# Adjacency counts in halves with a third half beside every fourth group, larger product rooms, and the last output chunks finished one by one

**Profile.** How to read it: one execution, slowest core, us unless ns; L and a number is a source line. 1 busy time by engine, 2 the same in 40 slices (tenths; PEclk the granted TensorE clock), 3 DMA queues, 4 the chain that set the end, 5 groups by cost and what they waited for, 6 DMA issues and landing times.

```text
span 568.1 us, 15671 instructions
## 1 busy us (share of the span) xinstructions
PE 473.3 (83%) x4912; PEld 384.3 (68%) x4912; DVE 443.3 (78%) x1717; ACT 327.1 (58%) x817; POOL 395.0 (70%) x423
## 2 busy tenths in 40 slices
PE   1387899888788888899878899889889889999894
PEld 0355677666576676687766677767667778777794
DVE  4499899898688768779778778887788886898462
ACT  1076677676466656556656556656566555665353
POOL 6777777777777777777777777777777777776000
PEclk9999999999698979888999888989999979999898
DMA  7623333333323333223333323333232332322022
GB/s 247 165 70 85 88 96 85 91 95 78 92 76 86 84 81 84 80 78 89 87 86 80 90 78 81 86 82 88 78 95 74 87 87 71 96 79 63 1 59 58
DMA packets 74341, 49.07 MB, mean 86 GB/s; under 512 B 53474, under 2 KB 67229, under 8 KB 74125
## 3 DMA queue, kind: packets, MB, share of 16 engines
q0 software_dynamic: 13312, 27.23, 17.1%
q1 hardware_dynamic: 60941, 20.77, 14.8%
HBM read 36.12 MB, written 1.60 MB: 66 GB/s over the span
## 4 chain that ended last, share of the span: by engine, by line
POOL 60%; issue 21%; PE 11%; DVE 3%; ACT 2%; DMA 1%; SPq 1%; POOLq 0%; DVEq 0%; ACTq 0%
POOL work L835 47%; POOL AT L835 13%; PE ps L870 7%; PE ps L927 1%; ACT AT L1083 1%; PE ps L943 1%; SPq L828 1%; PE ps L649 1%; DMA work<-in_x,idx 1%; DVE work L1019 1%; PE ps L914 0%; ACT rT L641 0%; PE ps L631 0%; DVE work L1053 0%; DVE work L1009 0%
## 5 line engine op out<-in xcount | busy, mean ns | idle before, releaser
L835 POOL DMA_INDIRECT work<-in_x,idx x336 | 318.4, 948 | 103.7 <-issue 101.5
L1083 ACT CAST AT<-ps 128x350 f32 x416 | 196.8, 473 | 69.4 <-ACT AT L1083 32.9
L943 PE MATMUL ps<-work 128*128 128x350 f16 x584 | 145.2, 325 | 21.4 <-ACT AT L1083 12.8
L1019 DVE TENSOR_SCALAR work<-ps,work 128x350 f16<-128x350 f16 x416 | 136.7, 393 | 1.1 <-issue 1.1
L870 PE MATMUL ps<-AT 128*128 128x128 bf16 (+1 forms) x1575 | 118.0, 229 | 0.4 <-DVE AT L722 0.4
L870 PEld LDWEIGHTS ps<-AT 128*128 128x128 f16 (+1 forms) x1575 | 101.1, 103 | 3.4 <-DVE AT L722 0.6
L914 PE MATMUL ps<-wc,work 99*128 99x128 bf16 x872 | 72.1, 232 | 31.8 <-DVE work L1053 15.1
L927 PE MATMUL ps<-work 128*128 128x39 f32 x672 | 92.1, 287 | 7.3 <-issue 5.9
L927 PEld LDWEIGHTS ps<-work 128*128 128x128 f32 x672 | 84.7, 198 | 18.2 <-issue 14.6
L1053 DVE TENSOR_TENSOR work<-ps,work 128x512 f32<-128x512 f32 x83 | 57.2, 689 | 49.2 <-DMA work<-in_x,idx 46.4
L835 POOL DMA_INDIRECT AT<-in_x,idx x80 | 75.5, 944 | 24.4 <-issue 24.1
(11 more groups left out here) (122 smaller groups left out, 432.3 us busy)
## 6 DMA issues: line engine op xcount, KB each, us to landing
work<-work SPq DMA_DIRECT2D x312, 32.0 KB
work<-in_x,idx POOLq DMA_INDIRECT x336, 2.4
work<-in_efT SPq DMA_DIRECT2D x52, 64.0 KB
hT<-in_xT SPq DMA_DIRECT2D x1, 1600.0 KB, 10.3
xb<-in_x SPq DMA_DIRECT2D x25, 64.0 KB
out<-work SPq DMA_DIRECT2D x6, 256.0 KB
AT<-in_x,idx POOLq DMA_INDIRECT x80
AT<-in_rows SPq DMA_DIRECT2D x1, 512.0 KB, 3.9
```

The costliest lines, as they stand in the source:

```text
L835: pool.indirect_dma_start(gathered_tile(u, j)[0:n, :], None, x, bass.IndirectOffsetOnAxis(idx[0:n, t:t + 1], 0))\
L943: mm = nc.tensor.matmul(psA[j % 2], own[j], mv[:, u % 2, j, :], start=True, stop=False, skip_group_check=True)
L1019: nc.vector.tensor_scalar(mv[:, k, j, :], iota_ps[:, 0:CCOLS], m_key[:, t:t + 1], None, ALU.is_equal).then_inc(mv_done, 1)
L1083: nc.scalar.copy(AT[:, :, bass.ds(base[j], CWIN)], psA[j % 2].rearrange("p (a w) -> p a w", w=CWIN)).then_inc(copied, 1)
```

**Old kernel.**

| what | value |
|---|---|
| median of 3 runs | 571.32 us |
| the profiled execution, its own time | 569.88 us |
| its span in the profile | 568.1 us |
| PE, PEld busy | 473.3, 384.3 us |
| DVE, ACT, POOL busy | 443.3, 327.1, 395.0 us |
| mean granted TensorE clock | 0.939 of full speed |
| gathers, first and last start | 416 of them; 3.46 us, 523.0 us |
| last product matmul ends | 560.15 us |
| last ScalarE write of output rows ends | 563.33 us |

**Reference program.**

```python
# 3125 nodes of 128 features, 53125 edges sorted by dst, fp32
e      = (edge_feat @ We1 + be1) @ We2 + be2
msg    = relu(e + x[src])
pooled = segment_sum(msg, dst, 3125)
h      = (1.0 + eps) * x + pooled
h      = relu(bn(h @ Wm1 + bm1)) @ Wm2 + bm2
x1     = layernorm(x + bn(h))
out1   = einsum('nd,od->no', x1, W1) + b1
aggr   = segment_sum(x1[src], dst, 3125)
out    = layernorm(x1 + out1 + einsum('nd,od->no', aggr, W2) + b2)
```

**Change tried.** Counts are now issued, written and copied by halves of a group (two tiles). The slots of groups 8, 12, ..., 84 (twenty of them) take a third half, so that the counts run ahead of the groups and are complete in slot 93. From the slot after that, the pairs of output chunks 5 and 6 are put straight into their final PSUM banks (HELD). ROOMS and LEAST of the plan differ, a node block's pipeline has one slot more (READY 4), with its last steps moved earlier or later within a slot. The repeats of matmuls stay, only not for counts in a slot with a third half. The output chunks come in the order 5, 0, 1, 2, 3, 4, 6; the last three no longer have one chunk's reciprocal and shift behind the next chunk's moments, and VectorE writes two of the four blocks of the sixth.

```diff
-READY = 3
+READY = 4
-LEAST = 12
+LEAST = 8
-EXTRA_FROM, EXTRA_EACH, EXTRAS = 8, 4, 0
+EXTRA_FROM, EXTRA_EACH, EXTRAS = 8,4,20
 def counted_in():
-    found, at = [], 0
+    halves = [(v, h) for v in range(GROUPS) for h in range(2)]
+    found = []
     for u in range(GROUPS):
...
+        extra = EXTRA_FROM <= u < EXTRA_FROM + EXTRAS * EXTRA_EACH and (u - EXTRA_FROM) % EXTRA_EACH == 0
+        found.append(halves[:2 + extra])
+        del halves[:2 + extra]
     return found
-HELD = ()
-ROOMS = [(20, 15), (45, 18), (60, 24), (80, 30)]
+HELD = (5, 6)
+ROOMS = [(20, 15), (60, 24), (76, 30), (93, 48)]
...
-        tiles = GROUP * len(COUNTED[u])
+        tiles = 2 * len(COUNTED[u])
-        if lacking > GEDGES:
+        if lacking > GEDGES and tiles == GROUP:
             counts[u] = 1
...
+        def node_act_end(act, u):
+            for q in at_slot(u, 3):
+                node_mid(act, q)
...
         def node_dve_begin(dve, u):
+            for q in at_slot(u, 4):
+                node_lo(dve, q)
+
+        def node_dve_early(dve, u):
             for q in at_slot(u, 3):
-                node_lo(dve, q)
+                node_rest(dve, q)
+                node_res(dve, q)
...
             for u in range(GROUPS):
-                for v in COUNTED[u][:1]:
-                    counts(v, (0, 1), 1 + COUNTS_AGAIN[u])
+                for v, h in COUNTED[u][:1]:
+                    counts(v, h, 1 + COUNTS_AGAIN[u])
                 if u:
                     sums(u - 1)
-                for v in COUNTED[u][:1]:
-                    counts(v, (2, 3), 1 + COUNTS_AGAIN[u])
+                for v, h in COUNTED[u][1:2]:
+                    counts(v, h, 1 + COUNTS_AGAIN[u])
                 fill(FILLERS[u][:begun(u)])
                 node_pe_counts(pe, u)
+                for v, h in COUNTED[u][2:]:
+                    counts(v, h, 1 + COUNTS_AGAIN[u])
...
-            def one_hots(v):
+            def one_hots(v, h):
...
-                nc.vector.tensor_tensor(mvc[:, k, :, :],
...
+                t = v * GROUP + 2 * h
+                nc.vector.tensor_tensor(mvc[:, k, 2 * h:2 * h + 2, :],
...
-        ORDER = [0, 1, 2, 3, 4, 5, 6]
-        HELD_EARLY = (0, 1, 5, 6)
+        ORDER = [5, 0, 1, 2, 3, 4, 6]
+        HELD_EARLY = (5, 0, 1, 6, 3)
...
+        WHOLE = CHUNKS - 2
+        BY_DVE = 2
+
         def outputs_dve(dve):
-            for i in range(CHUNKS):
+            for i in range(WHOLE):
                 output_front(dve, i)
                 if i:
                     output_back(dve, i - 1)
-            output_back(dve, CHUNKS - 1)
+            output_back(dve, WHOLE - 1)
+            for i in range(WHOLE, CHUNKS):
+                output_front(dve, i)
+                output_back(dve, i)
+            c = ORDER[WHOLE]
+            dve.wait_ge(f_shift, WHOLE + 1)
+            for b in range(BY_DVE, len(zones(c))):
+                d = zones(c)[b]
+                ins = nc.vector.tensor_scalar(fin[c][:, b, :], rows_of(d, d + 1), rstd[:, WHOLE % 2, b:b + 1],
+                                              shift[:, WHOLE % 2, b:b + 1], ALU.mult, ALU.add)
+            ins.then_inc(fin_half, 1)
```

More of the change, by code:

```diff
@@ L85 @@
 FILL = 36
-LEAST = 12
+LEAST = 8
 LATER = 4
-EXTRA_FROM, EXTRA_EACH, EXTRAS = 8, 4, 0
+EXTRA_FROM, EXTRA_EACH, EXTRAS = 8,4,20
 def counted_in():
-    found, at = [], 0
+    halves = [(v, h) for v in range(GROUPS) for h in range(2)]
+    found = []
     for u in range(GROUPS):
-        n = 2 if u >= EXTRA_FROM and (u - EXTRA_FROM) % EXTRA_EACH == 0 and u < EXTRA_FROM + EXTRAS * EXTRA_EACH else 1
-        found.append(list(range(at, min(at + n, GROUPS))))
-        at = min(at + n, GROUPS)
+        extra = EXTRA_FROM <= u < EXTRA_FROM + EXTRAS * EXTRA_EACH and (u - EXTRA_FROM) % EXTRA_EACH == 0
+        found.append(halves[:2 + extra])
+        del halves[:2 + extra]
     return found
 COUNTED = counted_in()
-COUNT_SLOT = {v: u for u, vs in enumerate(COUNTED) for v in vs}
+COUNT_SLOT = {v: u for u, halves in enumerate(COUNTED) for v, _ in halves}
 HOLD_FROM = COUNT_SLOT[GROUPS - 1] + 1
-HELD = ()
-ROOMS = [(20, 15), (45, 18), (60, 24), (80, 30)]
+HELD = (5, 6)
+ROOMS = [(20, 15), (60, 24), (76, 30), (93, 48)]
 def room_of(u):
@@ L456, in gnn_kernel @@
         fin_done = sem("fin_done")
+        fin_half = sem("fin_half")
         stored = sem("stored")
@@ L755, in node_pe_end @@
                 node_z(pe, q)
-        def node_act_begin(act, u):
-            for q in at_slot(u, 3):
-                node_mid(act, q)
         def node_act_relu(act, u):
@@ L773, in node_dve_begin, with node_dve_late @@
         def node_dve_begin(dve, u):
+            for q in at_slot(u, 4):
+                node_lo(dve, q)
+        def node_dve_early(dve, u):
             for q in at_slot(u, 3):
-                node_lo(dve, q)
-        def node_dve_hots(dve, u):
+                node_rest(dve, q)
+                node_res(dve, q)
+        def node_dve_late(dve, u):
             for q in at_slot(u, 1):
@@ L781, in node_dve_end @@
         def node_dve_end(dve, u):
-            for q in at_slot(u, 2):
-                node_rest(dve, q)
-                node_res(dve, q)
             for q in at_slot(u, 1):
@@ L929, in sums, with counts @@
                 mm.then_inc(p_done, 1)
[L931 to L938, removed]
+            def counts(v, h, times):
+                own = [ob[:, v % 2, j, :] for j in range(GROUP - 1)] + [ob_last[:, v % BUFS, :]]
+                ahead = [ob_last[:, (v - 1) % BUFS, :]] + own[:-1]
+                pe.wait_ge(ob_done, 2 * v + h + 1)
+                pe.wait_ge(mvc_done, 2 * v + h + 1)
+                for j in (2 * h, 2 * h + 1):
+                    t = v * GROUP + j
                     if t >= 2:
@@ L942, in counts @@
                     for _ in range(times):
-                        mm = nc.tensor.matmul(psA[j % 2], own[j], mv[:, u % 2, j, :], start=True, stop=False,
+                        mm = nc.tensor.matmul(psA[j % 2], own[j], mv[:, v % 2, j, :], start=True, stop=False,
                                               skip_group_check=True)
@@ L947, in counts @@
                     nc.tensor.matmul(psA[j % 2].rearrange("p (a w) -> p a w", w=CWIN)[:, :, 0], ahead[j],
-                                     mvc[:, u % 2, j, :], start=False, stop=True, skip_group_check=True)\
+                                     mvc[:, v % 2, j, :], start=False, stop=True, skip_group_check=True)\
                         .then_inc(a_done, 1)
@@ L1001, in edges_dve @@
         def edges_dve(dve):
-            def one_hots(v):
-                k = v % 2
+            def one_hots(v, h):
+                k, tiles = v % 2, range(2 * h, 2 * h + 2)
                 if v >= 2:
-                    dve.wait_ge(a_done, GROUP * (v - 1))
-                for j in range(GROUP):
+                    dve.wait_ge(a_done, GROUP * (v - 1) - 1 + h)
+                for j in tiles:
                     own = ob[:, k, j, :] if j < GROUP - 1 else ob_last[:, v % BUFS, :]
@@ L1010, in one_hots @@
                 ins.then_inc(ob_done, 1)
-                nc.vector.tensor_tensor(mvc[:, k, :, :],
[L1012 to L1015, removed]
+                t = v * GROUP + 2 * h
+                nc.vector.tensor_tensor(mvc[:, k, 2 * h:2 * h + 2, :],
+                                        iota_ps[:, 0:BLOCKS].unsqueeze(1).to_broadcast([P, 2, BLOCKS]),
+                                        c_key[:, t:t + 2].unsqueeze(2).to_broadcast([P, 2, BLOCKS]),
+                                        ALU.is_equal).then_inc(mvc_done, 1)
+                for j in tiles:
                     t = v * GROUP + j
@@ L1041, in edges_dve @@
             pieces = norms_dve(dve)
-            for v in COUNTED[0]:
-                one_hots(v)
+            for v, h in COUNTED[0]:
+                one_hots(v, h)
             windows(0)
@@ L1060, in edges_dve @@
                 if u + 1 < GROUPS:
-                    for v in COUNTED[u + 1][:1]:
-                        one_hots(v)
-                node_dve_hots(dve, u)
+                    for v, h in COUNTED[u + 1][:2]:
+                        one_hots(v, h)
+                node_dve_early(dve, u)
                 if 0 < u < GROUPS - 1:
@@ L1071, in edges_dve @@
                     pieces[u]()
+                node_dve_late(dve, u)
+                if u + 1 < GROUPS:
+                    for v, h in COUNTED[u + 1][2:]:
+                        one_hots(v, h)
                 evict(dve, u)
@@ L1076, in edges_act, with copy_counts @@
         def edges_act(act):
-            def copy_counts(u, of, base):
-                for j in of:
-                    t = u * GROUP + j
+            def copy_counts(v, h, base):
+                for j in (2 * h, 2 * h + 1):
+                    t = v * GROUP + j
                     act.wait_ge(a_done, t + 1)
@@ L1082, in copy_counts @@
                         act.wait_ge(copied, t)
-                    nc.scalar.copy(AT[:, :, bass.ds(base[j], CWIN)],
```

(17 more changed lines are left out.)

**Predicted.** Gathers were taken to pace the kernel up to 524 us, unchanged at 5.0 us a slot; only the end behind them would shrink, by about 4.5 us with VectorE as its limit, giving 567.0 us, range 563.0 to 573.0 us.

**After the run.** New time over old: 1.0525, so slower.

The changed kernel takes 601.26 us, the median of 4 runs (598.42 to 604.55), against 571.58 us for the kernel before, now the median of 4 runs. The ratio is 1.0525, with a 95% interval of 1.0458 to 1.0592: slower by 5%, where 567.0 us was forecast. The profiled execution has a span of 597.0 us against 568.1 us.

The account below looks back on a forecast made before the run.

Parts of the forecast that it names:

- Up to 524 us the kernel is paced by the gathers: Edge stage: four gathers of 948 ns and 0.31 us issue make each slot 5.0 us, 104 groups before and after.
- Means stay under 5.0 us, and the ring should absorb the uneven slots: Slots with third halves: mean slot time stays below the gathers' 5.0 us, and gather buffers take up longer single slots.
- 0.35 us of busy time a slot: VectorE in the slots: a third half costs about 1.4 us each fourth slot, on an engine 85% busy early.
- The strongest way to the other side: Slots: waits between engines push the mean past 5.0 us, gathers stall, some 8 us lost, 575 us; slower overall 0.19.
- The size of the end: After the gathers: 85 pairs left instead of 135, products 8.5 us less, but about 4.5 us gained.
- the limit: End of the kernel: VectorE's output steps bind, about 19.5 us from the first finished chunk, about 1 us in.

**Why the prediction was wrong.**

The main cause of the measured outcome: the slots of the edge stage became longer than the 5.0 us in which GpSimd gathers a group, so the gathers, which set the pace of the kernel, waited 34.3 us for buffers where they had waited 0.9 us. Two things in the change did it. The counts of the third half stand on TensorE ahead of the next group's feature matmuls, and ScalarE loads the bases by two or three register loads a slot where it had one. With only the features put ahead the wait fell to 14.0 us (580.0 and 583.2 us in two runs), with only one load for the first two halves to 16.5 us (577.85 us), and with both the kernel took 563.95 us, 1.2% less than the kernel before.

Point by point:

- "Up to 524 us the kernel is paced by the gathers" was right for the kernel before. That a slot lasts 5.0 us "whatever the other engines do" was not: it holds only while their loop is shorter, and it is why any longer slot costs its full excess once the buffers are used up.
- "Means stay under 5.0 us, and the ring should absorb the uneven slots" is the step that failed. It added 0.35 us of busy time a slot to VectorE's busy share. But VectorE was busy for less of the stretch from 60 to 160 us than before, 75.8 us against 84.7. A slot is a loop through VectorE, TensorE and ScalarE, and the third half went into that loop in series: one-hots, counts that wait for ScalarE's copies, only then the features, and VectorE idle for 3.05 us until they came. Slots 8 to 22 went from 4.15 to 5.77 us, 1.6 us each in the mean and not 0.35. The size of the added VectorE work, about 1.4 us for a third half, was not at fault.
- 5.0 us was also the wrong mark for the early slots. The first sum comes at about 29 us, when the gathers are already groups ahead. The kernel before used its slots of 4.15 us to catch up before the ring goes from 8 buffers to 4. The kernel after had not, and the debt fell due in one wait of 17.4 us: the sum of group 24 started 26.7 us behind that group's last gather, 2.6 us in the kernel before. The change also moved this switch forward by 8 groups. No run tested that alone; as slots 23 to 40 took 4.9 us against the gathers' 5.0, eight groups more would have taken an estimated 1 us off the wait.
- The register loads were not in the sum at all. On ScalarE one load of four values took 0.31 us; a load of two takes 0.49 us, and a slot has two or three. One load for the first two halves removed only part of it, 63.8 us of loads in all against 103.5 us (32.3 us in the kernel before), as a load of four that starts two tiles further on takes about 0.91 us. The loads stand ahead of the first copy of counts, behind the square root of a layer norm that waits for VectorE. In the kernel before with two such loads the time rose by only 0.34%, so it is a cost that slack hides until the third halves have used the slack up. The Trainium skill, PSUM — Partial Sum Buffer, section Engine vs sequencer instructions, says that ScalarE's queue is strictly first in, first out; the chain agrees: the first of slot 8's three loads runs beside the end of the root, and the other two and the copy follow one behind the other.
- The strongest way to the other side was told rightly in kind, "the waits between engines, not busy time, bind the slots", and mis-sized: 8 us lost in all was given, and the gathers' start slipped by 31.2 us. It was held for unlikely, and it was what happened.
- The size of the end was forecast well, its reason not. 85 pairs were estimated, 84 were left; 4.5 us were forecast, and from the last product run to the end 6.5 us were gained. But VectorE did not become the limit: it was busy for 14.5 of 24.6 us, and the chain of waits goes through TensorE's products for the first 11.75 us and later through ScalarE's writes. That the last slots, with 16 pairs each, leave TensorE no pause to catch up was not seen: it came into them late, and 4.2 us were lost behind the last gather. With features ahead and one load it was as busy, came in time, and the 4.2 us were gone.

What stays open is the share of the clock and of the repeats. From 60 to 160 us the granted clock of TensorE was 0.81 of full speed against 0.95 before, 0.98 with no third halves, 0.93 with the features ahead, 0.76 with only the loads changed and 0.87 with both. In slot 8 it stood at 0.50, the lower of the two levels (1.2 GHz), from 67.0 to 71.9 us, after TensorE had waited 1.37 us for a copy. The 20 feature matmuls of that slot took 2.31 us, where 12 took 0.84 us in the kernel before at the higher level. A part of the 1.6 us a slot is therefore the clock's, and a part that of repeated feature matmuls such as the eight more of slot 8, with which the plan fills a slot that has no repeats of counts; no run changed either alone. The Trainium skill, TensorE: Matmul & The Clock Gate, section A second HAM failure mode: psum-queue depth-cycling, tells of a kernel that cycled through its PSUM banks, in which short idle times of TensorE between groups of matmuls went with a clock that changed between its levels again and again. These traces bear that out only in part: from 60 to 160 us TensorE waited ahead of the counts for ScalarE's copies for 0.7 us in the kernel before and 6.9 us in the kernel after, but for 7.0 us with the features ahead, at a clock of 0.93.

**What to carry to other kernels.**

Work that is put into a loop of engines has to be priced by what stands behind it in each queue, not by the busy share of the engine that does it: the same instructions in another order were worth some 20 us here. In a pipeline whose producer is paced and starts ahead, the slots before the ring shrinks must be shorter than the pace and not just equal to it. Count the small instructions of a sequencer, such as register loads, as soon as a helper is called for smaller pieces.

**What the runs showed of the hardware.**

The time of a register load did not grow with the number of values. The instructions of the line that loads the bases, in the kernel before, after, and with one load (duration min, median, max in ns):

```profile
L989 ACTq TENSOR_LOAD <-bases x104: 304/308/408, 24.0 to 522.5; - x104
```

```profile
L993 ACTq TENSOR_LOAD <-bases x208: 483/493/573, 24.8 to 511.4; - x104
L993 DVEq TENSOR_LOAD <-bases x104: 302/306/377, 34.8 to 562.2; - x104
```

```profile
L993 ACTq TENSOR_LOAD <-bases x114: 304/486/997, 24.4 to 491.9; - x114
```

```profile
L993 ACTq TENSOR_LOAD <-bases x104: 304/308/379, 23.9 to 528.0; - x104
```

Four values on ScalarE took 308 ns, one value on VectorE 306 ns, two values on ScalarE 493 ns. The third line is of the kernel with one load for two halves: where a third half has shifted the start by two tiles, a load of four takes some 0.91 us, up to 997 ns. The last line is of the same loads without third halves, so without a shift: none is over 379 ns. What decides between one, two and a shifted four was not tried. The Trainium skill, Runtime: NRT & Kernel Launch, section Instruction fetch mechanics, gives about 200 ns a register for such a load; the four values here, loaded from SBUF in 308 ns, don't follow that rate.
